# A reordered prologue of a cross-attention: queries first, keys behind them, value projections in the first slot

### What is the reference?

```python
xn = layernorm(x)
q = xn @ Wq + bq             # 512 x 512, 16 heads of 32
k = ctx @ Wk + bk            # 8192 x 512
v = ctx @ Wv + bv
attn = softmax(q @ k.T * 32 ** -0.5)      # per head
x = x + (attn @ v) @ Wo + bo
...                          # self-attention and a mixture of 8 experts follow
```

### What does the change do?

x and the identity are loaded first, then the context's first block, Wk, Wq and Wv. TensorE runs 34 matmuls on a tile of ones before the turn of x. ScalarE does an early root and an early exponential on one column. The query products come directly after the turn; the key product of group 0 stands behind the first of them and that of group 1 behind the last. The value projections of groups 0, 1 and 2 and the key projection of group 2 are done in slot 0, between its scores; Wv's low half is made on VectorE after the queries and keys. GpSimd's queue stacks group 0's queries alone, then waits until group 0's keys are stacked, then stacks group 1's and those of groups 2 and 3; SyncE's queue stacks keys only. Value banks 6 and 7 alternate over the first three projections, and the high and low halves of groups 0 and 1's queries lie elsewhere in the probabilities' space.

```diff
@@ -26,6 +26,7 @@
+WARM = 34
...
@@ -159,7 +162,7 @@
             craw = [at(f"ctx_raw{i}", [P, NK, KB], cl_at + i * 4 * NK * KB) for i in range(2)]
             wv_raw, wk_raw = [at(n, [P, NK, C], dacc_at + i * size) for i, n in enumerate(("wv_raw", "wk_raw"))]
             oacc_at = s.oacc_at
-            qh, ql = [[at(f"{n}{i}", [P, 2, T], place + j * size // 2, F32R) for i, place in enumerate((pr_at, oacc_at))]
+            qh, ql = [[at(f"{n}{i}", [P, 2, T], place + j * size // 2, F32R) for i, place in enumerate((pr_at + 4 * size, oacc_at))]
                       for j, n in enumerate(("qh", "ql"))]
             SD = 16 * 2 * HG
@@ -173,7 +176,7 @@
                 def v_bank(m):
-                    return bank(ps, 6 if isinstance(m, int) and m < 2 else 7)
+                    return bank(ps, 6 if isinstance(m, int) and m in (0, 2) else 7)
                 def v_place(par, c, g):
@@ -185,32 +188,32 @@
                     pool.tensor_tensor(cl[par][:, k, :], craw[par][:, k, :], ch[par][:, k, :].bitcast(F32),
                                        ALU.subtract).then_inc(cl_done, 1)
-                def stack_q(eng, g, halves, done):
-                    eng.wait_ge(q_split, g + 2)
+                def stack(eng, b, g):
+                    m = b * G + g
+                    eng.wait_ge(kl_kept, m + 1)
+                    if not (isinstance(m, int) and m < 2):
+                        eng.wait_ge(sb_ready, m * CB - CB)
                     for j in range(HG):
-                        for half in halves:
-                            src = (qh, ql)[half][g // 2][D * j:D * j + D, :, :].bitcast(F32)
-                            eng.dma_start(qs[64 * half:64 * half + 64, j, g:g + 2, :].bitcast(F32)
+                        for half in range(2):
+                            eng.dma_start(ks[64 * half:64 * half + 64, g % 2, j, :].bitcast(F32),
+                                          k_halves(m)[D * j:D * j + D, :, :].bitcast(F32)).then_inc(k_stacked[g], 16)
+                def stack_q(eng, g, n, done):
+                    eng.wait_ge(q_split, g + n)
+                    for j in range(HG):
+                        for half in range(2):
+                            src = (qh, ql)[half][g // 2][D * j:D * j + D, g % 2:g % 2 + n, :].bitcast(F32)
+                            eng.dma_start(qs[64 * half:64 * half + 64, j, g:g + n, :].bitcast(F32)
                                           .rearrange("p g t -> p (g t)"),
-                                          src.rearrange("p g t -> p (g t)").unsqueeze(1).broadcast_to([D, 2, 2 * T]))\
+                                          src.rearrange("p g t -> p (g t)").unsqueeze(1).broadcast_to([D, 2, n * T]))\
                                .then_inc(done, 16)
                 @block.sync
                 def _(sp):
...
                     def load(b, par):
                         sp.wait_ge(k_made, b * G - G)
@@ -218,31 +221,29 @@
                         sp.dma_start(craw[par], src).then_inc(ctx_loaded, 16)
                     rows = "(k p) n -> p k n"
+                    sp.dma_start(x, d["x"].rearrange("(t p) c -> p t c", p=P)).then_inc(x_in, 16)
+                    sp.dma_start(s.ident[:, :], d["ident"]).then_inc(ident_in, 16)
                     sp.dma_start(craw[0], ctxT[:, :, 0:KB]).then_inc(ctx0_in, 16)
+                    sp.dma_start(wk_raw, d["Wk"].rearrange(rows, p=P)).then_inc(wk_in, 16)
+                    sp.dma_start(wq, d["Wq"].rearrange(rows, p=P)).then_inc(wq_in_q_out, 16)
+                    sp.dma_start(s.cols[:, :], d["cols"]).then_inc(small_in, 16)
                     sp.dma_start(wv_raw, d["Wv"].rearrange(rows, p=P)).then_inc(wv_in, 16)
-                    sp.dma_start(wk_raw, d["Wk"].rearrange(rows, p=P)).then_inc(wk_in, 16)
-                    sp.dma_start(x, d["x"].rearrange("(t p) c -> p t c", p=P)).then_inc(x_in, 16)
-                    sp.dma_start(s.ident[:, :], d["ident"]).then_inc(small_in, 16)
-                    sp.dma_start(s.cols[:, :], d["cols"]).then_inc(small_in, 16)
-                    sp.dma_start(wq, d["Wq"].rearrange(rows, p=P)).then_inc(wq_in_q_out, 16)
                     sp.dma_start(craw[1], ctxT[:, :, KB:2 * KB]).then_inc(ctx_loaded, 16)
-                    stack(0, 0)
-                    stack(0, 1)
-                    stack_q(sp, 0, (0, 1), q_stacked_first)
+                    stack(sp, 0, 0)
+                    stack(sp, 0, 1)
                     sp.wait_ge(q_split, G)
                     sp.dma_start(d["qT_d"].rearrange("(g p) n -> p g n", p=P), qf[:, :, :]).then_inc(wq_in_q_out, 16)
                     def blocks(it, last=False):
                         for par in range(2):
                             b = it * 2 + par
-                            stack(b, 2)
-                            stack(b, 3)
+                            stack(sp, b, 2)
+                            stack(sp, b, 3)
                             if not last:
                                 load(b + 2, par)
                             if not (last and par == 1):
-                                stack(b + 1, 0)
-                                stack(b + 1, 1)
+                                stack(sp, b + 1, 0)
+                                stack(sp, b + 1, 1)
...
@@ -254,12 +255,16 @@
                 @block.gpsimd
                 def _(pool):
                     pool.memset(s.eps[:, :], EPS).then_inc(consts, 1)
-                    pool.memset(s.ones[:, :], 1.0)
+                    pool.memset(s.ones[:, :], 1.0).then_inc(consts, 1)
+                    pool.wait_ge(s.ln.xn_done, NT)
                     for k in range(NK):
                         ctx_low(pool, 0, 0, k)
+                    stack_q(pool, 0, 1, q_stacked_first)
+                    pool.wait_ge(k_stacked[0], SD)
+                    stack_q(pool, 1, 1, q_stacked_second)
+                    stack_q(pool, 2, 2, q_stacked_pool)
                     for k in range(NK):
                         ctx_low(pool, 1, 1, k)
-                    stack_q(pool, 2, (0, 1), q_stacked_pool)
                     def blocks(it, last=False):
                         for par in range(2):
@@ -282,9 +287,12 @@
                                 pe.wait_ge(cl_done, b * NK + NK)
                             m = b * G + g
-                            if isinstance(m, int) and m < 2:
-                                if m:
-                                    pe.wait_ge(v_kept if kind == "v" else kl_kept, m)
+                            if isinstance(m, int) and m < 3:
+                                done, n = {"v0": (None, 0), "v1": (kl_kept, 2), "v2": (v_kept, 1),
+                                           "k0": (None, 0), "k1": (kl_kept, 1), "k2": (v_kept, 2)}[f"{kind}{m}"]
+                                if n:
+                                    pe.wait_ge(done, n)
                             elif kind == "v":
                                 pe.wait_ge(kl_kept, m)
@@ -334,7 +342,7 @@
                     def group_weighted(b, par, g):
                         if isinstance(b, int) and b * G + g == 0:
-                            pe.wait_ge(v_kept, 2)
+                            pe.wait_ge(v_kept, 3)
                         else:
                             pe.wait_ge(o_kept, b * G + g)
@@ -345,15 +353,11 @@
                             weighted(par, g, c)
-                    pe.wait_ge(w_low, 1)
-                    product(0, 0, "v", 0, 0, 9)
-                    pe.wait_ge(w_low, 2)
-                    product(0, 0, "k", 0, 0, 9)
-                    product(0, 0, "v", 1, 0, 9)
-                    product(0, 0, "k", 1, 0, 9)
-                    pe.wait_ge(small_in, 32)
+                    pe.wait_ge(consts, 2)
+                    for _ in range(WARM):
+                        pe.matmul(bank(ps, 5, P), s.ones[:, :], s.ones[:, :], start=True, stop=True)
+                    pe.wait_ge(ident_in, 16)
                     s.ln.tensor_turn(pe, 0, xn)
                     pe.wait_ge(wq_in_q_out, 16)
                     s.ln.wait_kept(pe, 0)
                     for g in range(G):
@@ -361,14 +365,31 @@
                             last = pe.matmul(bank(ps, g), wq[:, k, g * P:g * P + P], xnT[:, k, :],
                                              start=(k == 0), stop=(k == NC - 1))
                         last.then_inc(q_done, 1)
-                    pe.wait_ge(q_copied, 2 * G - 1)
+                        if g == 0:
+                            pe.wait_ge(cl_done, NK)
+                            pe.wait_ge(w_low, 1)
+                            product(0, 0, "k", 0, 0, 9)
+                    product(0, 0, "k", 1, 0, 9)
+                    pe.wait_ge(q_copied, 3)
                     pe.wait_ge(q_stacked_first, 16 * 2 * HG)
+                    def first_products(q):
+                        for kind, g, lo, hi in ((), (("v", 0, 0, 5),), (("v", 0, 5, 9),), (("v", 1, 0, 5),),
```

(61 more changed lines are left out.)

### What does the profiler show before the change?

The page is one execution under the profiler, slowest core; times in us unless marked ns, Lnnn a source line. Parts: engine busy times, 40 slices in busy tenths (PEclk is TensorE's granted clock), DMA queues, the critical chain, the costliest instruction groups (busy, mean ns, idle before and its releaser), DMA issues. The chain is left out here.

```text
span 1182.3 us, 17376 instructions
## 1 busy us (share of the span) xinstructions
PE 1104.5 (93%) x6005; PEld 730.9 (62%) x6005; DVE 957.1 (81%) x701; ACT 808.2 (68%) x923; POOL 236.7 (20%) x189
## 2 busy tenths in 40 slices
PE   5699999999999999999999999986999469999997
PEld 3366656565656666665656565632766458888885
DVE  3389898989889898989898998987335558888886
ACT  4278777777878787777778787754345317777775
POOL 2101201101011011010110110002520124444553
PEclk9899999999999999999999999998999569999999
DMA  7843444343534434444435343328750659999991
GB/s 230 194 124 87 126 107 104 102 110 97 130 81 123 115 89 122 109 100 104 106 98 133 77 127 86 93 48 256 129 130 1 246 225 352 379 347 359 352 354 57
DMA packets 73017, 183.58 MB, mean 155 GB/s; under 512 B 13867, under 2 KB 14891, under 8 KB 64190
## 3 DMA queue, kind: packets, MB, share of 16 engines
q1 hardware_dynamic: 68400, 170.16, 48.5%
q0 software_dynamic: 4576, 12.91, 4.1%
HBM read 101.07 MB, written 5.41 MB: 90 GB/s over the span
## 5 line engine op out<-in xcount | busy, mean ns | idle before, releaser
L549 DVE TENSOR_TENSOR den_acc<-den_acc,probs 128x2048 f32<-128x2048 f32 x220 | 512.5, 2329 | 72.5 <-ACT probs L427 65.3
L427 ACT ACTIVATE probs<-psum 128x1024 f32<-128x1024 f32 x448 | 425.2, 1037 | 181.4 <-PE psum L322 181.4
L322 PE MATMUL psum<-wide,k_stack 128*128 128x512 f32 x1024 | 305.7, 400 | 12.5 <-issue 10.4
L322 PEld LDWEIGHTS psum<-wide,k_stack 128*128 128x128 f32 x1024 | 187.2, 189 | 106.6 <-issue 63.2
L185 POOL TENSOR_TENSOR ctx_l<-ctx_raw,ctx_h 128x512 fp32r<-128x512 f32 x48 | 91.6, 1923 | 595.2 <-ACT ctx_h L431 595.2
L329 PE MATMUL psum<-probs,v 128*32 128x512 f32 x1792 | 205.3, 596 | 0.1
L1704 DVE TENSOR_TENSOR wsplit_l<-w,wsplit_h 128x2048 fp32r<-128x2048 f32 x68 | 154.3, 2287 | 5.7 <-ACT wsplit_h L1700 5.2
L1700 ACT CAST wsplit_h<-w 128x2048 fp32r<-128x2048 f32 x68 | 129.7, 1911 | 15.8 <-PE psum L2036 15.8
L329 PEld LDWEIGHTS psum<-probs,v 128*32 128x32 f32 x1792 | 51.8, 109 | 118.7 <-issue 118.2
L300 PE MATMUL psum<-wv_h,ctx_h 128*128 128x512 f32 x192 | 76.5, 398 | 13.1 <-DVE wv_l L511 12.1
L303 PE MATMUL psum<-ctx_h,wk_h 128*128 128x512 f32 x192 | 80.4, 419 | 0.0
(11 more groups left out here) (243 smaller groups left out, 1425.6 us busy)
## 6 DMA issues: line engine op xcount, KB each, us to landing
w<-in_w SPq DMA_DIRECT2D x68, 1024.0 KB, 7.2
k_stack<-k_split SPq DMA_DIRECT2D x504, 128.0 KB, 2.7
ctx_raw<-in_ctxT SPq DMA_DIRECT2D x16, 768.0 KB, 4.7
q_stack_s<-qh_s SPq DMA_DIRECT2D x8, 256.0 KB, 5.9
k_stack_s<-khl_s POOLq DMA_DIRECT2D x8, 256.0 KB, 7.1
x_in<-in_x SPq DMA_DIRECT2D x1, 1024.0 KB, 10.5
wq<-in_Wq SPq DMA_DIRECT2D x1, 1024.0 KB, 11.1
k_stack<-k_split_second SPq DMA_DIRECT2D x8, 128.0 KB, 2.7
```

Source lines behind the costliest of these rows:

```text
L322: last = pe.matmul(sbank(2 * (q % SP) + j), ks[:, g % 2, 2 * pair + j, c * P:c * P + P], qs[:, 2 * pair + j, g, :], start=True, stop=True)
L427: act.activation(pr[i % RING][:, 2 * pair:2 * pair + 2, :], ps[:, at * 1024:at * 1024 + 1024], ACT.Exp).then_inc((ea_done, eb_done)[pair], 1)
L549: dve.tensor_tensor(dacc[:, g, :, :], dacc[:, g, :, :], pr[i % RING][:, :, :], ALU.add).then_inc(den_added, 1)
```

### What were the times without the change?

| what | us |
|---|---|
| median of three runs (1182.71 to 1183.42) | 1182.76 |
| profiled execution, its own time | 1183.99 |
| span of its trace | 1182.3 |
| TensorE busy in the span | 1104.5 (93%) |
| VectorE, ScalarE, GpSimd busy | 957.1, 808.2, 236.7 |
| ScalarE's first cast of the context, which waited for its load issued at 0.92 | 6.00 |
| x, 1024 KB: issue at 2.48, time to landing | 10.5 |
| Wq, 1024 KB: issue at 4.81, time to landing | 11.1 |
| first projection of a value on TensorE, after Wv's low half | 12.07 |
| VectorE on x: moments from 13.61 to 16.34, normalisation from 18.27 to 20.19 | |
| one DMA of stacked keys, 128 KB: median from issue to landing | 2.7 |
| one DMA of stacked queries (high halves), 256 KB, from SyncE's queue and from GpSimd's: median to landing | 5.4, 9.2 |

### Did it help?

Change in run time: +0.53%.

The changed kernel takes 1188.77 us (median of seven runs, 1187.64 to 1192.35); the kernel before took 1182.79 us beside it. The ratio is 1.0053 with a 95% interval of 1.004 to 1.0066, so the change costs about 6 us. The profiled execution took 1187.84 us, its span 1186.2 us.

A forecast was written before the change was run, and what follows sets the result against it. It took a chain of latencies to bound the start, TensorE the rest. First score 15 us earlier, part given back in the first slot, left group 1 11 us earlier and later slots unchanged: 1172 us, range 1168 to 1177.

The forecast's parts named there:

- Query product 10 us earlier, near 16 us; first score near 35.5, only group 0's copies gating it: Prologue: first query product near 16 us, first score about 35.5 us, 15 us earlier, gated only by group 0's stacking.
- First slot about 14.5 us, with a 2 us wait for Wv's low half; before, about 10.5: First slot: 10.5 us before, plus 18 matmuls (4.1 us) and about 2 us wait, less some 2 us by higher clock.
- Group 1 thus starts near 50 us: End of first slot: group 1 starts near 50 us, 11 us earlier than before.
- The slower way out that I named: Stacks of groups 0 and 1 share DMA engines with keys, each holding TensorE some 8 us: 1187 us; slower, chance 0.03.
- Later slots are unchanged: Slots after the first: unchanged by the change, with TensorE busy for all 12 us of a typical slot.
- What the start gains reaches the end almost whole: From first score to end: TensorE is the bound, so the start's gain should reach the end almost whole.

### Why was the prediction wrong?

I forecast 1172 us, 11 us less; the change made the kernel 6 us slower. **The main cause of the slowdown is an address**: the new 8-byte tile, to which ScalarE's early root and early exponential write, moves the context's halves, the values and the probabilities by 32 bytes, and with that a slot takes about 0.1 us longer, in some 60 slots. The kernel before with nothing but an unused tile of 8 bytes at that place took 1187.92 us, 5.0 us more than without; with the tile moved behind these buffers, the changed kernel took 1184.78 us, 4.0 us less than the change as made. Why the address matters stays open. **The main cause that the earlier start brought nothing** is the copying of queries beside keys: with the queries of groups 2 and 3 held back until group 1's keys were stacked, the changed kernel took 1183.77 us, 5.0 us less; with both repairs, 1178.94 us, 3.4 us faster than before.

- *Query product 10 us earlier, near 16 us; first score near 35.5, only group 0's copies gating it.* Right: 16.11 and 35.81 us. It was close: GpSimd's queue, which waits for group 0's keys, goes on at 35.75 us.
- *First slot about 14.5 us, with a 2 us wait for Wv's low half; before, about 10.5.* Right for the work: TensorE was done with it at 50.6 us, after 14.8 us, 2.3 of them waiting for Wv's low half. The length before was misread from a window that ended at 61 us: group 1 began at 60.33, so that slot took 9.83 us, and 0.7 of the 11 us were not there to gain.
- *Group 1 thus starts near 50 us.* This step failed: 59.98 us, after a wait of 9.37 us for its keys, a wait that the sum put at nothing. I asked of the copies only what the first score needs. Group 1's keys are made 11 us later than before (their first copy is issued at 37.51 us, not 26.10), just when GpSimd's queue sends 3 MB of queries. They landed after 9.9 us, by the median, instead of 2.7. The slower way out that I named, with a chance of 3 in 100, was of this kind and had about the right length (8 us for 9.37), but it put a wait at groups 0 and 1 both, where only group 1 was held, and blamed the stacks of groups 0 and 1: with the queries of groups 2 and 3 alone held back, the keys landed after 4.3 us and group 1 did not wait. That its 1187 us lie near the 1188.77 measured is luck, as it left the slots as they were.
- *Later slots are unchanged.* This step failed too, and it turned no change into a loss. The work of a slot was unchanged, its pace was not: a value matmul that followed the last by 227 ns now follows by 231 to 235, at the same granted clock of 1.00. With 18 products for each of 64 groups, 5 ns more each are 18 x 64 x 5 ns = 5.8 us, as an estimate. I read the diff for what its instructions do, and not for where its allocation puts the loop's buffers.
- *What the start gains reaches the end almost whole.* This held: in the kernel with both repairs group 3's start, the loop's last weighting and the median all came 3.3 to 3.4 us earlier than before. But the gain itself was smaller than 11 us even there. Group 1 began 8.5 us earlier and without a wait, group 2 then waited 3.53 us for its keys, and the slots of groups 1 and 2 took 15.99 and 14.04 us instead of 13.30 and 11.56. I take it that 3 MB of queries, 1 MB of keys for each group and the 1 MB of queries stored to memory have to pass while the first slots run, so that what no longer holds group 1 holds group 2; no run tested that.

### What carries over to other kernels?

When a prologue is shortened, list every transfer that its old length hid, and ask of each of the next two or three stages, not the first alone, what its transfers now share the DMA engines with. Put a new tile, however small, where it leaves the buffers of the hot loop at their addresses, and compare the length of a steady-state slot before and after to a hundredth of a microsecond: 0.1 us in each of some 60 slots was more than the 3.4 us that this prologue gave in the end. An unused tile in the old kernel tells such an effect from everything else in a diff in one run.

### What did the runs show of the hardware?

TensorE's pace in this loop depends on where the loop's buffers lie in SBUF. With weights and stacked operands in place and the context's halves, values and probabilities moved by 32 bytes, the mean of a value matmul went from 389 to 396 ns, and the loop from the start of group 2 to the last weighting from 719.2 to 725.4 us; moved by 64 bytes the matmul took 395 ns; moved back, 389 ns again, and the loop 719.3 us. The Trainium skill ("SBUF — State Buffer", section "Specifications (TRN2)") gives SBUF cachelines of 16 bytes. Both shifts are whole multiples of that, so the place within such a line was the same in the fast and the slow kernels and is not what decides here.

Which access suffers is open, and it is not simply that of a moved operand. The value matmul streams Wv, which stayed in place, against context halves that moved. The scores, both of whose operands stayed, went from 397 to 400 ns; the weightings, both of whose operands moved, stayed at 596. The other engines' buffers moved as well, and which bits of an address count was not tried.

Copies issued from two queues delayed each other. Beside 3.15 MB of queries from GpSimd's queue, eight copies of 128 KB from SyncE's took 9.9 us each to land and 14.17 us to issue; without them 2.7 and 5.11 us. In the 24 us in question 60.4% of the engines' time went to GpSimd's queue and 29.7% to SyncE's, which had less to move (1.89 MB), so these shares do not tell how the engines choose between queues.
